# Self-attention on one core: the next head group's projections placed in this pass, maxima by 512 keys, norms without filler products

### Which function is being tuned?

```python
def _L0_attn_ref(x, w_q, w_k, w_v, w_o):
    ...
    q = _apply_rope(q, cos, sin)
    k = _apply_rope(k, cos, sin)
    scores = jnp.einsum('bqhd,bkhd->bhqk', q, k) / math.sqrt(d)
    coefs = jax.nn.softmax(scores, axis=-1)
    coefs = jnp.where(causal[None, None], coefs, 0.0)   # masked after the softmax
    out = jnp.einsum('bhqk,bkhd->bqhd', coefs, v).reshape(B, S, H)
    return out @ w_o.T

def _L3_xattn_ref(x, xa, Wqkv, bqkv, Wqkv_aux, bqkv_aux, Wo, bo, g):
    ...
    dots = jnp.einsum('bhqd,bhkd->bhqk', q, k) * scale
    p = jax.nn.softmax(dots, axis=-1)
    h_main = jnp.einsum('bhqk,bhkd->bhqd', p, v)
    ...
```

### What does the change do?

Four parts. The projections of pass `it + 1`, with their rotation and splitting, are issued one unit at a time within pass `it`, behind the units of scores listed in `AT` (16, 18, 20, 22, or two later with the rotation), through PSUM banks 6 and 7; the copies of q into per-head rows (`single_out`) follow there as well. The last pass is written out apart. The second maxima are made and reduced in halves of 512 keys, one bank each, and the two halves combined at the end. The first turn of the output comes at unit 16 in place of 20. The fillers of `norm_transpose` are gone. The copy of the second batch entry's input is asked for once the values of the last pass of the first entry are made.

```diff
@@ norm_transpose
-        unread = st.ps("unread", [P, 512])
...
-                    keep_going(c, pe, unread[:], 16)
                     for pr in range(PAIRS):
                         pe.wait_ge(s["ready"], pr + 1)
...
-                        keep_going(c, pe, unread[:], 1)
@@ self_attention
+        half = st.sb("half", [P, 2, ST // 2, HC, 1])
+        LAST = B * NC4 - 1
+        AT = [n + (2 if rope is not None else 0) for n in range(NU2 // LH, NU2 // LH + 2 * nU, 2)]
+        EARLY = 0
+        def passes(eng, one):
+            for bi in range(B):
+                with eng.Fori(0, NC4 if bi < B - 1 else NC4 - 1) as ci:
+                    one(bi * NC4 + ci, bi, ci, False)
+            one(LAST, B - 1, NC4 - 1, True)
@@ gpsimd
-                with pool.Fori(0, B) as bi:
-                    pool.wait_ge(s["v_mm"], bi * NC4 + 1)
-                    pool.tensor_copy(xb[:], c.xT[:, :, bass.ds(bi * S, S)]).then_inc(s["x_ready"], 1)
+                for it in range(B * NC4):
+                    pool.wait_ge(s["v_mm"], it + 1)
+                    if it % NC4 == 0:
+                        bi = it // NC4
+                        pool.tensor_copy(xb[:], c.xT[:, :, bi * S:(bi + 1) * S]).then_inc(s["x_ready"], 1)
+                    else:
+                        pool.sem_inc(s["x_ready"], 1)
@@ tensor
+                def project(it, u):
+                    which, h = kind_half(u)
+                    if u == 0:
+                        pe.wait_ge(s["x_ready"], it + 1)
+                        pe.wait_ge(s["w_in"], it * WI + WI)
+                    elif kinds == 4:
+                        pe.wait_ge(s["rot"], it * nU + u)
+                    elif u >= 2:
+                        pe.wait_ge(s["rot"], it * nU + (u - 1))
+                    for g in range(kinds // 2):
+                        bank = 6 + g if kinds == 4 else 7 - u % 2
+                        for k in range(KC):
+                            last = pe.matmul(ps[:, bank, :], w[:, which + 2 * g, k, :],
+                                             xb[:, k, h * 512:(h + 1) * 512], start=(k == 0), stop=(k == KC - 1))
+                    last.then_inc(s["proj"], 1)
...
-                        def second_maxima(n):
-                            pe.wait_ge(s["mx_done"], it * (2 * MH) + (MH + n))
-                            maxima(MH + n, 6)
+                    def half_maxima(m, h, ready):
+                        hd, t = m % HC, m // HC
+                        pe.matmul(ps[:, 6 + h, :], qm[:, hd, t * P:(t + 1) * P], part[:, 0, 1, h * 512:(h + 1) * 512],
+                                  start=True, stop=True).then_inc(ready, 1)
+                    def second_maxima(n):
+                        for h in range(LH):
+                            if n >= 1:
+                                pe.wait_ge(s["half_done"], it * (LH * MH) + (LH * n + h - 1))
+                            half_maxima(MH + n, h, s["half_mm"])
...
-                            if n == MH + 4:
-                                turn(0)
-                        turn(1)
+                        if n == MH:
+                            turn(0)
+                        if not final and n in AT:
+                            u = AT.index(n)
+                            if u == (0 if kinds == 4 else 1):
+                                pe.wait_ge(s["o_done"], it * LH + 2)
+                            project(it + 1, u)
+                    if not final:
+                        pe.wait_ge(s["rot"], (it + 1) * nU + nU)
+                    turn(1)
@@ scalar, behind the exponential of unit n
+                        if not final and n - 3 in AT:
+                            first_part(it + 1, AT.index(n - 3))
+                        if not final and n - 5 in AT:
+                            second_part(it + 1, AT.index(n - 5))
@@ vector
-                        for n in range(NU2):
-                            if n < MH:
-                                maximum(MH + n, 6)
-                            if n == MH - 1:
-                                place_maxima(1)
+                    def half_maximum(n):
+                        for h in range(LH):
+                            dve.wait_ge(s["half_mm"], it * (LH * MH) + (LH * n + h + 1))
+                            dve.tensor_reduce(half[:, h, n // HC, n % HC, :], ps[:, 6 + h, :], AX.X, ALU.max,
+                                              negate=True).then_inc(s["half_done"], 1)
+                    for n in range(NU2):
+                        if n < MH:
+                            half_maximum(n)
+                        if n == MH - 1:
+                            dve.drain()
+                            dve.tensor_tensor(negmax[:, ST // 2:ST], half[:, 0], half[:, 1], ALU.min)
+                            place_maxima(1)
...
+                        if not final and n - 1 in AT:
+                            rotate(it + 1, AT.index(n - 1))
+                        if not final and n == AT[2] + 3:
+                            single_out(it + 1, 0)
+                        if not final and n == AT[3] + 5:
+                            single_out(it + 1, 1)
```

More of the change, by code:

```diff
@@ new lines, in _ @@
+                for it in range(B * NC4):
[5 more added lines that the diff above has]
+                        pool.sem_inc(s["x_ready"], 1)
+                    for u in range(nU + 2):
+                        if rope is not None and u < nU:
+                            pool.wait_ge(s["rot"], it * nU + (u + 1))
+                            pool.tensor_tensor(unit(qk[:], u), t1[:, u % 2, :], t2[:, u % 2, :], ALU.add).then_inc(s["sum"], 1)
+                        if 1 <= u <= nU:
+                            pool.wait_ge(s["p1"], it * nU + u)
+                            pool.tensor_tensor(unit(qk[:], u - 1), unit(qk[:], u - 1), unit(part[:, 0], u - 1),
+                                               ALU.subtract).then_inc(s["rest"], 1)
+                        if u >= 2:
+                            pool.wait_ge(s["p2"], it * nU + (u - 1))
+                            pool.tensor_tensor(unit(part[:, 2], u - 2), unit(qk[:], u - 2), unit(part[:, 1], u - 2),
+                                               ALU.subtract).then_inc(s["p3"], 1)
@@ new lines, in project, with one, value, maxima @@
+                    last.then_inc(s["proj"], 1)
+                for u in range(nU):
+                    project(0, u)
+                def one(it, bi, ci, final):
+                    def value(t):
+                        for k in range(KC):
+                            last = pe.matmul(ps[:, 4, t * CD:(t + 1) * CD], xb[:, k, t * P:(t + 1) * P],
+                                             w_v[:, k, :], start=(k == 0), stop=(k == KC - 1))
+                        if t == ST - 1:
+                            last.then_inc(s["v_mm"], 1)
+                    def maxima(m, bank):
+                        hd, t = m % HC, m // HC
+                        for h in range(LH):
+                            last = pe.matmul(ps[:, bank + h, :], qm[:, hd, t * P:(t + 1) * P], part[:, 0, 1, h * 512:(h + 1) * 512],
+                                             start=True, stop=True)
+                        last.then_inc(s["mx_mm"], 1)
+                    def stack(r):
+                        which = 1 if r < 2 * HC else 0
+                        hd, h = (r // 2, r % 2) if which else (r % HC, (r - 2 * HC) // HC)
+                        if r >= 2:
+                            pe.wait_ge(s["stacked"], it * NR + (r - 1))
+                        out = ps[0:SR, 6 + r % 2, :]
+                        for a in range(3):
+                            last = pe.matmul(out, place16[:, (hd * 2 + which) * 3 + a, :], part[:, a, which, h * 512:(h + 1) * 512],
+                                             start=(a == 0), stop=(a == 2), skip_group_check=True)
+                        if which == 0:
+                            for t in range(4):
+                                last = pe.matmul(out[:, t * P:(t + 1) * P], nm_row[:, 4 * h + t, hd, :], ident16[:],
+                                                 start=False, stop=True, skip_group_check=True)
+                        last.then_inc(s["stack"], 1)
+                    pe.wait_ge(s["p1"], it * nU + (nU - 1))
+                    pe.wait_ge(s["qm"], it * LH + 1)
+                    for m in range(EARLY, MH):
+                        if m >= EARLY + 2:
+                            pe.wait_ge(s["mx_done"], it * (MH - EARLY) + (m - EARLY - 1))
+                        if m == EARLY + 1:
+                            pe.wait_ge(s["rot"], it * nU + nU)
+                        maxima(m, 2 * (m % 2))
+                        if m == 0:
+                            pe.wait_ge(s["o_done"], it * LH + 1)
+                        if m < ST:
+                            value(m)
+                        elif m < MH - LATE:
+                            if m == ST:
+                                pe.wait_ge(s["p3"], it * nU + 2)
```

(122 more changed lines are left out.)

216 lines of the change are left out of this document (86 added, 130 removed).

### What did one profiled run look like?

How to read it: one execution, slowest core, us unless ns; L and a number is a source line. 1 busy time by engine, 2 the same in 40 slices (tenths; PEclk the granted TensorE clock), 3 DMA queues, 4 the chain that set the end, 5 groups by cost and what they waited for, 6 DMA issues and landing times. The chain is left out here.

```text
span 6721.1 us, 72352 instructions
## 1 busy us (share of the span) xinstructions
PE 5229.7 (78%) x24464; PEld 3070.2 (46%) x24464; DVE 3609.0 (54%) x5841; ACT 2128.0 (32%) x3091; POOL 1015.4 (15%) x762
## 2 busy tenths in 40 slices
PE   6777877857784487679877878788787778787999
PEld 3333332234453233245566666676664333244665
DVE  4656648833336749755555555555544555553112
ACT  3444448910621310022222222222213444531111
POOL 2110100012001124352211111111101111032001
PEclk8999989978996799899988999899899999998999
DMA  1000000031000000000000000000000000001220
GB/s 36 7 4 7 4 7 1 0 119 51 6 5 15 23 17 0 6 9 31 0 11 5 5 5 1 5 5 5 5 13 13 4 4 2 2 11 66 99 90 19
DMA packets 79859, 120.42 MB, mean 18 GB/s; under 512 B 13310, under 2 KB 61770, under 8 KB 78344
## 3 DMA queue, kind: packets, MB, share of 16 engines
q1 hardware_dynamic: 75016, 108.86, 4.8%
q0 software_dynamic: 4608, 8.44, 0.4%
HBM read 101.77 MB, written 19.66 MB: 18 GB/s over the span
## 5 line engine op out<-in xcount | busy, mean ns | idle before, releaser
L677 DVE TENSOR_REDUCE l3x_s_negmax<-l3x_s_ps 128x1 f32<-128x1024 f32 x256 | 304.3, 1220 | 129.7 <-PE l3x_s_ps L482 129.6
L1085 PE MATMUL l0x_rho<-l0x_z,l0x_sel 128*77 128x512 f32 x616 | 302.7, 615 | 75.5 <-DVE l0x_z L1049 67.7
L677 DVE TENSOR_REDUCE l0a_negmax<-l0a_ps 128x1 f32<-128x1024 f32 x256 | 304.2, 1219 | 91.7 <-PE l0a_ps L482 90.3
L1020 ACT ACTIVATE l0x_h<-l0x_feT,l0x_txb 128x1024 f32 x308 | 330.8, 1138 | 20.8 <-DVE l0x_z L1049 19.2
L647 ACT ACTIVATE l3x_s_pt<-l3x_s_ps 128x1024 f32<-128x1024 f32 x256 | 247.2, 1023 | 129.8 <-PE l3x_s_ps L542 129.4
L2866 PE MATMUL l3a_p_ps<-l3a_wsb,xT 128*128 128x512 f32 x512 | 239.6, 632 | 47.6 <-issue 39.5
L482 PE MATMUL l0a_ps<-l0a_part,l0a_qm 128*128 128x512 bf16 x512 | 171.9, 421 | 128.0 <-DVE l0a_negmax L677 75.0
L482 PE MATMUL l3x_s_ps<-l3x_s_part,l3x_s_qm 128*128 128x512 bf16 x512 | 167.5, 411 | 114.9 <-DVE l3x_s_negmax L677 63.3
L3077 POOL TENSOR_TENSOR l3a_i_Lm<-l3a_i_LT,l3a_masks 128x512 f32<-128x512 f32 x96 | 125.5, 1307 | 724.9 <-PE l3a_i_ps L2999 370.2
L2335 DVE TENSOR_TENSOR_SCAN l2a_r_M<-l2a_r_dl,l2a_r_kv 128x1024 f32<-128x1024 f32 x64 | 213.7, 3339 | 5.8
L1085 PEld LDWEIGHTS l0x_rho<-l0x_z,l0x_sel 128*77 128x77 f32 x616 | 79.7, 149 | 297.3 <-DVE l0x_z L1049 207.8
(11 more groups left out here) (891 smaller groups left out, 11920.4 us busy)
## 6 DMA issues: line engine op xcount, KB each, us to landing
l0f_w<-in_l0f_W SPq DMA_DIRECT2D x16, 512.0 KB, 8.8
l3f_w<-in_l3f_g SPq DMA_DIRECT2D x8, 1024.0 KB, 5.0
l3f_w<-in_l3f_u SPq DMA_DIRECT2D x8, 1024.0 KB, 7.1
l3f_w<-in_l3f_d SPq DMA_DIRECT2D x8, 1024.0 KB, 5.9
l3a_wsb<-in_l3a_w SPq DMA_DIRECT2D x9, 512.0 KB, 3.6
l0a_w<-in_l0a_wqk SPq DMA_DIRECT2D x8, 512.0 KB, 3.5
l0f_e_xr<-rows_in SPq DMA_DIRECT2D x5, 512.0 KB, 4.8
rows_out<-l0f_e_er SPq DMA_DIRECT2D x5, 512.0 KB, 3.2
```

What stands on the lines that cost most here:

```text
L677: dve.tensor_reduce(negmax[:, m // HC, m % HC, :], ps[:, bank:bank + 2, :], AX.XY, ALU.max, negate=True).then_inc(s["mx_done"], 1)
L1020: last = act.activation(h[:, t % 2, k, :], feT[:, k, bass.ds(bi * S, S)], ACT.Tanh, bias=txb[:, k, bass.ds(bi * S2 + t, 1)])
L1085: last = pe.matmul(rho[0:S2, hf, :], sel[:, S2 - 1 - t:2 * S2 - 1 - t], z[:, t % 2, hf * 512:(hf + 1) * 512], start=(t == 0), stop=(t == S ...
```

### What were the times without the change?

| | |
|---|---|
| median of 3 runs | 6727.35 us (6717.03 to 6732.27) |
| profiled execution, its time / its span | 6722.84 us / 6721.1 us |
| TensorE busy | 5229.7 us, 78% |
| VectorE busy | 3609.0 us, 54% |
| ScalarE busy | 2128.0 us, 32% |
| GpSimd busy | 1015.4 us, 15% |
| first sum of a rotation (L441), first and last start in `l0a` | 49.2 and 811.7 us |
| bias added to a projection (L673), first and last start in `l3x_s` | 5121.0 and 5792.5 us |
| maxima reduced (L677), 256 in each stage | 304.2 us busy in `l0a`, 304.3 us in `l3x_s`, mean 1219 and 1220 ns |
| idle of TensorE before the projections of `l0a` until the copy of the input (L435) | 15.8 us in all |
| maxima products (L482) in `l3x_s`, idle of TensorE before them until a reduction (L677) | 63.3 us |

### Did it help?

Faster: a run takes 2.3% less time than it did.

The changed kernel took 6568.33 us (median of 4 runs, 6561.08 to 6569.73) against 6722.19 us of the kernel before (4 runs, 6716.68 to 6732.27): a ratio of 0.9767, 95% interval 0.9750 to 0.9784. The profiled execution took 6568.09 us, its span is 6566.1 us, against 6722.84 us and 6721.1 us.

A forecast was written before the change was run, and what follows sets the result against it. It took TensorE's idling in the chain at pass boundaries and VectorE's waits between second maxima as the removable time: 28 + 35 + 16 + 72 - 8 = 143 us less, 6585 us, range 6525 to 6640.

The forecast's parts named there:

- boundaries with rotation: Seven pass boundaries of l0a: taking the alternating projection chain off them saves about 4 us each, 28 us.
- copy of the input: In both attention stages: the copy of the second entry's input becomes hidden, some 8 us each, 16 us.
- second maxima: Both attention stages: halves in two banks save 5 us per l3x_s pass, 4 us per l0a pass, 72 us.
- norms: Norms: removed fillers save little and cold starts behind some may cost; 8 us charged in all.
- boundaries without rotation: Seven pass boundaries of l3x_s: taking the alternating projection chain off them saves about 5 us each, 35 us.
- 2 us of the projections find idle time: Projections moved among the busy units of l0a: 2 us of them find TensorE idle; none in l3x_s.
- The danger I had named: Later units of l0a: masks and copies stall TensorE; part of the slower case, 0.03 for slower.
- The norms keep VectorE's pace: Norms: VectorE keeps setting their pace, so removing the fillers saves little.
- cold starts that I charged: Behind some norms without fillers: cold starts may cost, within the 8 us charged for the norms.
- The way to end slower: l0a masks and copies stall TensorE, norms hand on half clock: all gain given back, 6745 us; slower 0.03.

### Why the prediction held, and which of its steps failed

The forecast was 6585 us, 143 us less; 6568.33 us came, 154 us less. The direction and the range held. That the sum comes so close is in good part luck: the boundaries with rotation came out 44 us worse than forecast and the copy of the input 16 us worse, while the second maxima, the other boundaries and the norms came out 22, 11 and 37 us better, 8 of these last through a clock that no edit was meant to change.

The main cause of the gain is the second maxima by 512 keys in two banks. With that part alone the kernel took 6643.03 us against 6721.45 us, half of the gain; its attention stages were 94 us shorter (41.3 us with masks, 52.9 us without). I had put 72 us on it. The mechanism was the forecast one, the products of one half running beside the reduction of the other. A pair of maxima takes 3.09 us in place of 3.85 us, where I had said 3.2 us. The term was sized too small by a quarter: 6.6 us a pass without masks in place of 5 us, 5 us with them in place of 4 us.

The boundaries without rotation. I took 5 us for each of seven, 35 us. With the overlap of the passes alone (fillers and whole maxima put back, 6696.29 us for the kernel) that stage was 46.2 us shorter, 6.6 us a boundary. The mechanism was right: the projections hide next to nothing and lengthen the later units by 6.8 us (29.5 us between the two output copies of a pass, 22.7 us before), against 13.7 us won from there to the first output copy of the next pass (58.7 us, about 72.4 us before). I had counted 12.3 us for it, less the turn and plus the clock.

The boundaries with rotation are the step that failed. I forecast 28 us less; with the overlap alone the kernel was 16.4 us slower up to the norm behind that stage. Three things were mis-sized. First, I let 2 us of the projections find idle time, and next to none did: with GpSimd's work cut to 8 columns, so that masks hardly delay TensorE, a pass took at most 39.8 us between its two output copies against 25.6 us in the last pass, which has no projections, 14.2 us more for 14.0 us of products. Second, I charged 3 us a pass for VectorE's rotations and copies ahead of the masks. The trace shows a wait of 6.63 us, and its larger part is a thing that I did not think of: VectorE's masks and copies slow to GpSimd's pace while GpSimd splits the next pass beside them, 1.37 us for a mask in place of 0.42 us. With that cut of GpSimd's work the kernel took 6523.49 us (one run), 45 us less than the changed one, with the same order of instructions on every engine; that stage became 47.5 us shorter. An estimate from the two runs: without the contention the boundaries would have given 47.5 - 16.4 = 31 us, near the 28 us forecast. With the copies moved behind the masks and GpSimd's work whole it took 6558.04 us, about 10 us less (8 us by the ratios, whose intervals overlap); its trace has that stage 12.4 us shorter. So contention, not the order alone, takes back the gain of this stage. The danger I had named, masks and copies that stall TensorE, was right in place and wrong in cause. The trace of the kernel before held the warning: there too a set of four copies took 3.96 us beside GpSimd's splitting, and the masks ran at 0.42 us at a time when GpSimd was idle (its first operation of the next pass starts at 265.16 us, the last mask of this one at 256.77 us). Third, the first pass became 7 us longer (89.8 us from its first projection to the first copy of its output, 82.7 us before), because four products a unit with one pair of banks must wait for each rotation, 1.4 to 1.6 us three times, and because both sets of copies now stand ahead of the maxima.

The copy of the second entry's input, 16 us, was a plain misreading. The 15.8 us of waiting were one wait, at the start of the stage, and it is there after the change as well (15.49 us). At the change of batch entry the copy took 1.89 us, and TensorE has no wait for it in the trace of the kernel before. A total must be looked up with its number of times before it is shared among places.

The norms were forecast as a loss of 8 us and were a gain. With only the fillers removed the kernel took 6693.85 us against 6721.45 us (ratio 0.9965, 0.9951 to 0.9979). "The norms keep VectorE's pace" was wrong for most of them: the first transposes run at half clock, TensorE is the slower engine there, and a filler of 0.42 us stood in each pair's 1.28 us. In two norms of layer 1 VectorE did set the pace (TensorE waited 0.74 us for it ahead of nearly every pair), and these gained 0.8 us each. The cold starts that I charged are there (more transposes at half clock without fillers) but cost less than the fillers did. Of the 28.7 us that the trace shows, 14 to 19 us can be put down to the norms themselves; 8 us are the cross-attention of layer 1 at 18.4 us in place of 26.4 us, and these are not shown to come from the fillers.

The way to end slower was priced at 6745 us. Giving back the whole gain would have ended at the 6727 us of the kernel before; the 18 us on top had no sum behind them.

Term by term, forecast and measured, in us:

| term | forecast | measured |
|---|---|---|
| boundaries with rotation | -28 | +16 |
| boundaries without rotation | -35 | -46 |
| copy of the input | -16 | 0 |
| second maxima, both stages | -72 | -94 |
| norms | +8 | -29 (14 to 33 less by the ratio), of it 8 in a stage without fillers |
| sum | -143 | -153; the changed kernel's span: -155 |

The measured terms come from three kernels, each with one part of the change; their scatter in the stages that no part touches (17 us more in a stage of layer 3 with the maxima by 512 keys alone) is left out.

### What carries over to other kernels?

Moving work out of a serial boundary into a saturated stretch gained here only the waits of the boundary, not the work; count the busy share of where it goes to, and list which engines will now run side by side that did not before. A product and its reduction that share one buffer are cheap to split: half the width in two buffers gave here more than the whole reordering of the passes. Fillers that should hold the clock are worth a look at the granted clock behind them: here the real work was still at half clock, and they stood in its way. And before a difference between two traces is put down to an edit, compare the granted clock of the stages that the edit doesn't touch: one of them gave 8 us here.

### What did the runs show of the hardware?

VectorE operations whose inputs all lie in SBUF (masks, bf16 copies) slow to one per GpSimd operation while GpSimd runs operations of the same kind: 1.37 us in place of 0.42 us, and 3.90 us in place of 1.17 us for four copies; with GpSimd's operations 8 columns wide no mask took over 0.43 us. An operation with one input in PSUM is spared: the eight rotations (L671) of the kernel before that ran beside a GpSimd operation took at most 0.68 us, as did the others. Timelines of VectorE and GpSimd in the kernel before, a rotation in the middle of a GpSimd operation, and then the copies:

```profile
274.63 0.68 DVE L671 TENSOR_TENSOR l0a_t<-l0a_ps,l0a_cs 128x512 f32<-128x512 f32 x1
275.23 3.96 DVE L696 COPY l0a_qm<-l0a_part 32x512 bf16<-32x512 bf16 x4
```

```profile
274.29 1.15 POOL L450 TENSOR_TENSOR l0a_part<-l0a_qk,l0a_part 128x512 bf16<-128x512 f32 x1
```

GpSimd gives up far less: the same operation took 1.34 us beside the masks. The Trainium skill, page "SBUF — State Buffer", section "Who interferes with whom", states that a VectorE operation with two inputs in SBUF contends with a GpSimd operation that reads SBUF, over a pair of ports that the two share. The section "Summary: rules for kernel authors" of the same page adds that the second to issue is blocked until the first has finished. The trace agrees with both: the starts of the masks step with those of GpSimd's operations, 1.3 us apart, and each such mask ends 0.3 us after the operation beside which it began.

After a long wait within a busy pass TensorE's granted clock was lower. Timeline of TensorE in the kernel after: behind the 6.63 us of idling in `l0a` the granted clock was 0.60 from 269.0 to 274.5 us, the next products ran at half clock (0.66 us for those that take 0.43 us), and four score products took 1.89 us in place of 1.03 us:

```profile
270.01 1.89 PE L559 MATMUL l0a_ps<-l0a_stacked 115*128 115x512 bf16 x4
...
273.87 0.43 PE L591 MATMUL l0a_ps<-l0a_diag,l0a_v 128*32 128x128 f32 x8
```

By 273.87 us it was at full clock again. So this wait cost more than its own length. With the copies moved last a wait of 2.93 us left the products behind it at full clock (0.43 us).
